# A fourth buffer in the hidden chain of an attention and expert kernel, with one more slot of lag

## What was changed

Units, high parts and low parts get four buffers each, indexed by the running number of the block, and the down matmuls come four slots behind. The tail's steps move one slot later with them. On VectorE the low parts always stand at the end of a slot; in slots 0, 1, 2 and 16 they stood ahead of the masks of the attention's scores. On TensorE the turn of the routing weights in slot 14 comes after the states' matmuls. On GpSimd the low part of the up weights, once at the start, moves from `mid` slot 0 to slot 7, behind the first norm's power.

```diff
-LAG = 3
-EARLY_LOWS = (0, 1, 2, 16)
-OUT_SLOTS = (6, 7)
+LAG = 4
+RING = 4
+OUT_SLOTS = (7, 8)
...
-        units = [sb(f"units{i}", [128, GROUP]) for i in range(3)]
-        hidden_hi = [sb(f"hidden_hi{i}", [128, GROUP], F32R) for i in range(3)]
-        hidden_lo = [sb(f"hidden_lo{i}", [128, GROUP], F32R) for i in range(3)]
+        units = [sb(f"units{i}", [128, GROUP]) for i in range(RING)]
+        hidden_hi = [sb(f"hidden_hi{i}", [128, GROUP], F32R) for i in range(RING)]
+        hidden_lo = [sb(f"hidden_lo{i}", [128, GROUP], F32R) for i in range(RING)]
...
+        def place(n, g):
+
+            return (BLOCKS * g + n) % RING
...
-                cols, h = slice(128 * n, 128 * n + 128), n % 3
+                cols, h = slice(128 * n, 128 * n + 128), place(n, g)
...
-                if tail and n == 3:
+                if tail and n == 4:
                     t = g - 1
 
                     pe.wait_ge(kv_copied, reached(SEQS * min(t + 3, GROUPS)))
...
-                if mid and n == 14:
-                    pe.wait_ge(weight_done, reached(m + 1))
...
                 if front and n == 14:
...
+                if mid and n == 14:
+                    pe.wait_ge(weight_done, reached(m + 1))
...
-                act.wait_ge(down_done, reached(BLOCKS * g + (n - 2 if n >= 3 else {0: -1, 1: 0, 2: -2}[n])))
-                nc.scalar.activation(hidden_hi[n % 3][:, :], units[n % 3][:, :], ACT.Copy
+                act.wait_ge(down_done, reached(BLOCKS * g + n - RING + 1))
+                nc.scalar.activation(hidden_hi[place(n, g)][:, :], units[place(n, g)][:, :], ACT.Copy
...
-                    before = n - 3 if n >= 3 else {0: 15, 1: 16, 2: 14}[n]
-                    in_group = g if n >= 3 else g - 1
+                    in_group, before = divmod(BLOCKS * g + n - RING, BLOCKS)
...
-                if n in EARLY_LOWS:
-                    low_parts(n, g, ffn, tail)
                 if mid and n < 3:
                     masked_probs(m, 1 + n)
...
-                if tail and n == 3:
+                if tail and n == 4:
                     t = g - 1
                     dve.wait_ge(y_turned, reached(t + 1))
...
-                if n not in EARLY_LOWS:
-                    low_parts(n, g, ffn, tail)
+                low_parts(n, g, ffn, tail)
...
-                if g == -1 and mid and n == 0:
+                if g == -1 and mid and n == 7:
                     pool.wait_ge(up_split, 1)
                     G.tensor_tensor(up_lo[:, :], up_raw, up_hi[:, :].bitcast(F32), ALU.subtract
                                     ).then_inc(up_split, 1)
```

More of the change, by code:

```diff
@@ L251, in slot @@
                     sp.dma_start(down_raw, down_d).then_inc(down_loaded, 16)
-                if tail and n == 7:
+                if tail and n == 8:
                     t = g - 1
@@ L526, in slot @@
                             last.then_inc(kv_ready if c == 2 else kv_odd_ready, 1)
+                if mid and n == 14:
+                    pe.wait_ge(weight_done, reached(m + 1))
+                    pe.wait_ge(x1_hi_done, reached(m + 1))
+                    for i in range(TILES):
+                        last = nc.tensor.transpose(mid_banks[1][0:EXPERTS, 128 * i:128 * i + 128],
+                                                   weight[:, EXPERTS * i:EXPERTS * (i + 1)], ident)
+                    last.then_inc(weight_turned, 1)
                 if front and n == 16:
@@ L585, in slot @@
                         act.wait_ge(hidden_lo_done, reached(VECTOR_LOWS * in_group + vector_lows(before)))
-                    nc.scalar.activation(units[n % 3][:, :], up_banks[2 * n % 3][:, :], ACT.Silu
+                    nc.scalar.activation(units[place(n, g)][:, :], up_banks[2 * n % 3][:, :], ACT.Silu
                                          ).then_inc(silu_done, 1)
@@ L702, in low_part @@
                 dve.wait_ge(hidden_hi_done, reached(BLOCKS * g + n + 1))
-                V.tensor_tensor(hidden_lo[n % 3][:, :], units[n % 3][:, :],
-                                hidden_hi[n % 3][:, :].bitcast(F32), ALU.subtract).then_inc(hidden_lo_done, 1)
+                V.tensor_tensor(hidden_lo[place(n, g)][:, :], units[place(n, g)][:, :],
+                                hidden_hi[place(n, g)][:, :].bitcast(F32), ALU.subtract).then_inc(hidden_lo_done, 1)
             def masked_probs(m, pair):
@@ L847, in slot @@
                     dve.wait_ge(silu_done, reached(BLOCKS * g + n + 1))
-                    V.tensor_tensor(units[n % 3][:, :], up_banks[(2 * n + 1) % 3][:, :], units[n % 3][:, :], ALU.mult
+                    V.tensor_tensor(units[place(n, g)][:, :], up_banks[(2 * n + 1) % 3][:, :], units[place(n, g)][:, :], ALU.mult
                                     ).then_inc(gated_done, 1)
-                if n in EARLY_LOWS:
-                    low_parts(n, g, ffn, tail)
                 if mid and n < 3:
@@ L942, in slot @@
                     pool.wait_ge(gated_done, reached(BLOCKS * g + n + 1))
-                    G.tensor_tensor(units[n % 3][:, :], units[n % 3][:, :],
+                    G.tensor_tensor(units[place(n, g)][:, :], units[place(n, g)][:, :],
                                     weight_wide[:, (n - 1) % (2 * PIECE), :], ALU.mult
@@ L952, in slot @@
                     G.tensor_tensor(rstd2[:, :], var2[:, :], neg_half[:, :], ALU.pow).then_inc(rstd2_done, 1)
-                if tail and n == 4:
+                if tail and n == 5:
                     t = g - 1
@@ L974, in slot @@
                     pool.wait_ge(hidden_hi_done, reached(BLOCKS * g + n))
-                    b = (n - 1) % 3
+                    b = place(n - 1, g)
                     G.tensor_tensor(hidden_lo[b][:, :], units[b][:, :], hidden_hi[b][:, :].bitcast(F32), ALU.subtract
```

## The program it belongs to

```python
q, k = np.exp(split(x @ Wq.T + bq)), np.exp(split(x @ Wk.T + bk))
kv = cumsum(k[..., :, None] * v[..., None, :], axis=seq)
out = einsum(q, kv) / sum(q * cumsum(k))
x = layernorm(x + out @ Wo.T + bo)
topk_idx, topk_w = gate(x)
h = silu(x @ gate_e.T) * (x @ up_e.T)
y = sum_over_top8(topk_w * (h @ down_e.T)) + shared(x)
x = layernorm(x + y)
```

## The kernel as it stood

| what | before |
|---|---|
| median of 3 runs | 471.41 us (471.31 to 475.52) |
| the profiled execution's own time, its span | 473.09 us, 471.3 us |
| mean granted TensorE clock | 0.968 |
| TensorE busy | 433.1 us (92%) |
| VectorE busy | 347.5 us (74%) |
| GpSimd busy | 282.1 us (60%) |
| ScalarE busy | 279.7 us (59%) |
| 127 to 179 us: TensorE, VectorE, ScalarE, GpSimd busy | 51.44, 42.04, 33.83, 33.45 us of 52 |

### One profiled run, no edit

One profiled execution on the slowest core, in us unless ns is written; L12 is line 12 of the kernel. 1 busy time (PEld: TensorE's weight loads), 2 busy tenths in 40 slices (PEclk: granted clock), 3 DMA queues, 4 the chain that ended last, 5 costly groups with the idle time before them and its releaser, 6 DMA issues.

```text
span 471.3 us, 10702 instructions
## 1 busy us (share of the span) xinstructions
PE 433.1 (92%) x3914; PEld 337.1 (72%) x3914; DVE 347.5 (74%) x909; ACT 279.7 (59%) x522; POOL 282.1 (60%) x208
## 2 busy tenths in 40 slices
PE   5858799999999999999999999999999899899982
PEld 3745687778777887778777787778777687567761
DVE  3657567798868977797868977798969758767552
ACT  3926245863688447863697447864697336555642
POOL 3564257665577467656577367755577256756781
PEclk9977699999999999999999999999999989999997
DMA  7300743254442724164433734163443504363700
GB/s 247 153 0 3 176 98 82 55 132 101 113 91 58 173 58 110 37 147 86 111 91 81 151 79 105 26 154 74 111 91 88 121 18 101 84 141 71 167 10 22
DMA packets 28660, 44.94 MB, mean 95 GB/s; under 512 B 1984, under 2 KB 10432, under 8 KB 28224
## 3 DMA queue, kind: packets, MB, share of 16 engines
q1 hardware_dynamic: 28608, 44.26, 40.8%
HBM read 41.64 MB, written 2.62 MB: 94 GB/s over the span
## 4 chain that ended last, share of the span: by engine, by line
PE 56%; DVE 15%; POOL 10%; issue 8%; ACT 5%; DVEq 0%; ACTq 0%; POOLq 0%
PE bank L320 53%; POOL units L943 5%; DVE units L848 3%; POOL hidden_lo L976 2%; DVE hidden_lo L703 2%; POOL rstd L962 2%; DVE x L735 2%; ACT L586 1%; DVE stats L723 1%; ACT hidden_hi L567 1%; DVE bank L878 1%; ACT units L586 1%; PE bank L478 1%; PE bank L433 1%; PE bank L465 1%
## 5 line engine op out<-in xcount | busy, mean ns | idle before, releaser
L943 POOL TENSOR_TENSOR units<-units,weight_wide 128x512 f32<-128x512 f32 x128 | 176.6, 1386 | 143.9 <-DVE units L848 132.2
L586 ACT ACTIVATE units<-bank 128x512 f32<-128x512 f32 x136 | 81.0, 596 | 90.7 <-PE bank L320 78.0
L703 DVE TENSOR_TENSOR hidden_lo<-units,hidden_hi 128x512 fp32r<-128x512 f32 x112 | 101.9, 911 | 35.6 <-ACT hidden_hi L567 34.6
L848 DVE TENSOR_TENSOR units<-bank,units 128x512 f32<-128x512 f32 x136 | 92.7, 682 | 30.5 <-PE bank L320 16.5
L567 ACT ACTIVATE hidden_hi<-units 128x512 fp32r<-128x512 f32 x136 | 85.7, 631 | 47.4 <-POOL units L943 36.7
L320 PE MATMUL bank<-hidden_hi,down_hi 128*128 128x512 f32 x136 | 57.8, 425 | 8.6 <-DVE hidden_lo L703 4.2
L320 PE MATMUL bank<-x_hi,gate_hi 128*128 128x512 f32 x136 | 63.2, 465 | 0.9 <-DVE units L848 0.9
L320 PE MATMUL bank<-x_hi,up_hi 128*128 128x512 f32 x136 | 54.8, 403 | 2.2 <-ACT units L586 2.2
L320 PE MATMUL bank<-x_lo,gate_hi 128*128 128x512 f32 x136 | 54.6, 402 | 0.0
L320 PE MATMUL bank<-x_hi,gate_lo 128*128 128x512 f32 x136 | 54.6, 401 | 0.0
L320 PE MATMUL bank<-x_hi,up_lo 128*128 128x512 f32 x136 | 54.3, 399 | 0.0
(11 more groups left out here) (105 smaller groups left out, 685.2 us busy)
## 6 DMA issues: line engine op xcount, KB each, us to landing
weight_wide<-weight_d SPq DMA_DIRECT2D x62, 512.0 KB, 6.8
xT<-xT_in SPq DMA_DIRECT2D x8, 256.0 KB, 7.2
x_tok<-x_in SPq DMA_DIRECT2D x8, 256.0 KB, 7.2
out_dram<-out_sb SPq DMA_DIRECT2D x8, 256.0 KB, 2.3
weight_wide<-up_in SPq DMA_DIRECT2D x1, 1088.0 KB, 9.0
up_raw<-up_in SPq DMA_DIRECT2D x1, 1088.0 KB, 11.1
down_raw<-down_in SPq DMA_DIRECT2D x1, 1088.0 KB, 13.3
weight_d<-weightT SPq DMA_DIRECT2D x8, 64.0 KB, 1.6
```

What stands on the lines that cost most here:

```text
L586: nc.scalar.activation(units[n % 3][:, :], up_banks[2 * n % 3][:, :], ACT.Silu).then_inc(silu_done, 1)
L703: V.tensor_tensor(hidden_lo[n % 3][:, :], units[n % 3][:, :], hidden_hi[n % 3][:, :].bitcast(F32), ALU.subtract).then_inc(hidden_lo_done, 1)
L848: V.tensor_tensor(units[n % 3][:, :], up_banks[(2 * n + 1) % 3][:, :], units[n % 3][:, :], ALU.mult).then_inc(gated_done, 1)
L943: G.tensor_tensor(units[n % 3][:, :], units[n % 3][:, :], weight_wide[:, (n - 1) % (2 * PIECE), :], ALU.mult).then_inc(hidden_done, 1)
```

## Measured

The edit saved 1.3% of the run time.

| what | before | after |
|---|---|---|
| median, with the runs made beside the change | 471.86 us | 465.18 us (462.81 to 469.10) |
| ratio to before, 95% interval | 1 | 0.9874 (0.9831 to 0.9917) |
| span of the profiled execution | 471.3 us | 467.3 us |
| mean granted TensorE clock | 0.968 | 0.969 |
| a steady group | 52.5 us | 51.9 us |

The account below looks back on a forecast made before the run. TensorE, busy 92% of the span, was taken as the bound; 5 to 6 us from buffers and lag, about 1.1 from the earlier norm and perhaps 0.3 from the turn summed to 6.5 us: 465.0 us, range 460.0 to 470.5.

Parts of the forecast that it names:

- TensorE bounds the steady groups, and the low parts' waits can go: Steady groups: TensorE idles about 0.5 us in 52; down matmuls' waits for low parts (4.2 and 3.1 us) go, VectorE's partly.
- The three up banks take part of it back: Up matmuls keep three banks; where VectorE gates late, TensorE passes the down matmuls and stops at the bank instead.
- Buffers and lag return 5 to 6 us: Down and up matmuls: fourth buffer and one more slot of lag return 5 to 6 us, of about 12 at most.
- 9.5 us of matmul waits: Down matmuls waiting for low parts (4.2 and 3.1 us), up matmuls for Silu (2.2 us), in 23 events.
- The later turn saves 0.3 us: Routing weights on TensorE: turning them later saves perhaps 0.3 us.
- The masks as a danger: Rival on VectorE: masks and second-norm statistics, nearer the first norm, make gating late; chance of slower 0.10.
- The price of 475.4 us: That rival's time: 0.5 us of bank waits in each of 8 groups without any gain; slower 0.10.
- The earlier first norm saves 1.1 us: At the start, with GpSimd's up low part behind the first norm's power, the norm comes about 1.1 us earlier.

## Review

### Why the prediction was right in its time and wrong in some of its parts

The time was forecast at 465.0 us, faster by over 1% as the likeliest; it came at 465.18, a ratio of 0.9874 (0.9831 to 0.9917). "The moves" below are the three changes of order in the diff: masks ahead of the low parts on VectorE, the turn of the routing weights behind the states' matmuls on TensorE, the up low part behind the first norm's power on GpSimd.

**The main cause.** A steady group went from 52.5 to 51.9 us, 3.7 us over six intervals, and this takes the four buffers, the lag of four, the masks ahead of the low parts and the later turn of the weights together. Buffers and lag alone left the groups at 52.6 us, the moves alone at 52.5. In a group TensorE met several waits in a row: late low parts at the down matmuls, the turn of the routing weights, the masks that free a bank for the denominators. Taking away one let TensorE run early into the next. Another 2.3 us came at the end (78.3 to 76.0 us from the last of the first norm's powers, which GpSimd runs once a group), and these are the buffers and the lag alone: without the moves it was 76.1. In that stretch Silu had sat idle for 7.3 us until low parts freed its buffer; after the change it sat idle for 2.6 us in all, 2.3 of them for TensorE.

**TensorE bounds the steady groups, and the low parts' waits can go: right.** Idle time of the weight loads ahead of the down matmuls fell from 26.1 to 8.8 us, and no wait for GpSimd's low part was left. VectorE's were expected to go only in part; of 4.2 us all went but one event of 1.7 in the last group. Those of Silu were expected to go mostly and stayed mostly, 2.2 to 1.7 us.

**The three up banks take part of it back: right.** Idle time of the weight loads ahead of the gate matmuls rose from 9.2 to 15.0 us, 9.4 of it for the gating that frees the bank. It comes with buffers and lag: with these alone it was 15.6.

**Buffers and lag return 5 to 6 us: wrong as an attribution.** This is the step that failed. The prediction added up 9.5 us of matmul waits over the whole span and took them for a loss of the steady groups; only 3.3 us of them stood there, 5.5 in the last group, where 2.3 came back. It discounted the gain for one next wait, the bank that the gating frees, and did not look for others. With buffers and lag alone, six waits for the routing weights (5.6 us of idle loads in all) stood in place of the low parts', beside 5.7 us for the gating; with the turn moved as well, TensorE waited for the masks, 2.8 us in six. In the traces buffers and lag alone lose 0.1 us in each of six groups and win 2.2 at the end, some 1.6 us. The whole time with them alone was 468.41 us, a ratio of 0.9911 (0.9875 to 0.9946), which is 2.5 to 5.9 us less than before. Where the difference lies is not shown; the start differs by some 4 us between the traces.

**The later turn saves 0.3 us: mis-sized.** The list of matmul waits before has one wait of 0.5 us for the turn. Where the low parts no longer hold TensorE back the turn meets its wait in every group: with masks, buffers and lag in place it took the group from 52.24 to 51.88 us, 6 x 0.36 = 2.2 us. With the low parts ahead of the masks it took nothing, 52.6 to 52.6. At the start it may cost something: from the routing to the second first-norm power two kernels with the early turn took 38.1 and 38.3 us, and the same two with the late turn 40.7 both, at a granted clock of 0.66 against 0.51 and 0.53 from 45 to 60 us. These are single executions, and whether the turn has a part in it is open.

**The masks as a danger: it did not come.** The price of 475.4 us supposed that masks and second-norm statistics make VectorE gate late and TensorE wait 0.5 us a group for banks without any gain. With buffers and lag in place, the masks' new order brought the group from 52.59 to 52.24 us, 6 x 0.35 = 2.1 us: a low part has a slot to spare, a mask that frees a bank has not. The statistics were not moved alone. With three buffers a part of the fear shows: with the moves alone VectorE's gating sat idle 15.4 us for Silu from 75 to 392 us, against 5.9 before, but no wait of TensorE for the gating stands in its list there, and the group stayed at 52.5.

**The earlier first norm saves 1.1 us: wrong.** The norm itself did come earlier by that much: from the attention's product to the power 4.43 us, against 5.60. But the low part, moved behind the power, ran beside the two scans of the key sums, which took 5.60 us instead of 1.26 and stand ahead of the routing. Attention's product to routing was 12.29 us, and 12.12 before. With the low part put back ahead of the power, and nothing else, the kernel took 464.42 us, not slower than the change, and the scans 1.26. The prediction followed the one operation that had been held up and not what would run beside the low part in its new place.

The Trainium skill bears on this last step. Its page "SBUF — State Buffer", section "Who interferes with whom", says that a VectorE instruction with two inputs in SBUF contends with a GpSimd instruction that reads SBUF, and that the one that comes second is blocked until the other ends. The trace agrees: these scans have the keys in SBUF for both inputs, and the first, begun 1.34 us after the low part, ended 0.54 us behind it (3.98 us long); the second ended 0.54 us behind GpSimd's next operation (1.69 us long). With GpSimd idle beside them the two took 1.26 us.

That the total came out right is thus in part luck: errors that cancel. The forecast of 6.5 us had 5.1 for buffers and lag, 1.1 for the start and 0.3 for the turn. The traces have about 1.6 for buffers and lag alone, nothing for the start, 2.2 for the turn, and 2.1 for the masks' order, which was not forecast. How the last two share their 4.3 us (6 x 0.71) depends on the order in which they are made, as the turn gives nothing without the masks.

### What to carry to other kernels

Before pricing a longer pipeline by the waits that it removes, list for each engine the next wait in program order and ask whether it was hidden by the one removed, and see in which stretch of the span the waits stand: a buffer can be worth nothing in the steady part until the waits behind it are moved too, and a move nothing until the buffer is there. When work with slack and work that frees a bank stand side by side on one engine, the bank's goes first once the other has a slot to spare. When a long GpSimd operation is moved off one VectorE operation, look at what VectorE runs beside it in its new place.

### What the runs showed of the hardware

A stall that no theory had: in some executions, changed or not, one steady group is 4 to 5 us longer than its neighbours. After the change it is the one from 282.50 to 339.38 us, 56.88 us. TensorE stops inside the matmuls of the attention, for nothing that the profile names (timeline of TensorE, then its windows: stretch us, TensorE busy, loads busy, VectorE, ScalarE and GpSimd busy with their counts, granted clock, DMA share, GB/s):

```profile
318.18 0.42 PE L324 MATMUL bank<-probs,v_pair 128*32 128x64 f32 x15
321.49 1.14 PE L324 MATMUL bank<-probs,v_pair 128*32 128x64 f32 x49 [2.89 <-issue]
```

```profile
317.00:321.00 4.00, 1.61 (x24) 1.30 (x23) 2.62 (x5) 0.82 (x2) 1.27 (x1) 1.00 0.59 139
321.00:325.00 4.00, 3.51 (x55) 2.85 (x55) 0.00 (x0) 0.75 (x2) 0.00 (x0) 0.62 0.02 4
```

The granted clock is 0.62 in the 4 us after the stop, so part of the stretch runs at the lower of the two levels. Before, one group had the same (56.38 us, a stop of 2.11), and so had two of the experiments (56.22 and 56.43 us); in the kernel with buffers and lag alone one stop of 1.79 us made a group of 54.66. It is part of why single executions of one kernel lie several microseconds apart, and why the groups were compared where it was absent. What causes it was not tried. One lead: from 317 to 323 us the DMA view shows two packets of a queue for instructions (0.03 MB), and the DMA engines are busy until shortly after TensorE stops; but other stretches have such packets and no stop.
